# Recommendation tower: an eleventh 1,000-row table looked up by one-hot products from the third unit on, and ids brought in batches to a ring

### What is the reference?

```python
e = jnp.stack([tbl_0[ids[:, 0]], ..., tbl_25[ids[:, 25]]], axis=1)   # (2048, 26, 128)
T = jnp.concatenate([r_dense[:, None, :], e], axis=1)                # (2048, 27, 128)
Z = jnp.einsum('bnd,bmd->bnm', T, T)
z = Z[:, iu0, iu1]                                                   # pairs n < m: 351 values
h = jnp.concatenate([z, r_dense], axis=1)                            # 479
h = jnp.maximum(h @ W_top1 + b_top1, 0.0)                            # 512
h = jnp.maximum(h @ W_top2 + b_top2, 0.0)                            # 256
y = h @ W_top3                                                       # 1
```

### What was edited?

From the third unit on (`ADDED = 2`) one more 1,000-row table is looked up by one-hot products instead of by gathers. It is loaded into the place of `w2`, converted and split during the second unit, and `w2` is loaded after that. From then on a round of each tile holds one table less. The ids are no longer loaded once a unit and made relative by ScalarE: they come in batches of three tables to a ring of nine places, and VectorE compares them with full row numbers, made once by GpSimd (`numbers`). The order of tables and of raw loads at the start changes, with three tables read unsplit in the first unit as before. The pacing of the gathers is adapted.

```diff
-ONEHOT = 10
+ONEHOT = 11
...
+    added = [f for f in small if f not in onehot and any(r[0] == f + 1 and len(r) > 1 for r in rounds)][-1]
+    return onehot + [added], rounds, [[n for n in r if n != added + 1] for r in rounds]
...
-    LOOKS_FIRST = ((1, 0), (3, 2), (5, 4), (6, 7), (8,), (9,))
-    LOOKS = ((0, 2), (4, 6), (7, 8), (9, 1), (3,), (5,))
-    WHOLE = (1, 3, 5)
+    LOOKS_FIRST = ((7, 0), (8, 1), (9, 2), (3, 4), (5,), (6,))
+    LOOKS_SECOND = ((0, 1), (2, 3), (4, 5), (6, 7), (8,), (9,))
+    LOOKS = ((0, 1), (2, 3), (4, 5), (6, 7), (8, 9), (10,))
+    FEW = 10
+    ADDED = 2
+    WHOLE = (7, 8, 9)
+    LATE = 10
+    BATCH = 3
+    BATCHES = 3
...
-        ids_near = sb("ids_near", [P, 2, K, Q], F16)
+        ids_near = sb("ids_near", [P, BATCHES * BATCH, Q], F16)
+        numbers = sb("numbers", [P, CH], F32)
...
+        raw += [table_at(w2[:].rearrange("p c f -> p (c f)"), 0)]
...
         def looks(u):
-            return LOOKS if u else LOOKS_FIRST
+            return LOOKS_FIRST if u == 0 else LOOKS_SECOND if u < ADDED else LOOKS
+        def rounds_of(u):
+            return rounds_more if u < ADDED else rounds_less
...
+            def load_ids_near(b):
+                first, end = K + BATCH * b, min(K + BATCH * (b + 1), K * UNITS)
+                place = b % BATCHES * BATCH
+                sp.wait_ge(hot_ready, ids_used(b))
+                sp.dma_start(ids_near[:, place:place + end - first], ids_rows.rearrange("u k q -> (u k q)")[first * Q:end * Q]
+                             .rearrange("(o x) -> o x", o=1).to_broadcast([P, (end - first) * Q])
+                             ).then_inc(ids_near_landed[b % BATCHES], 16)
...
                 load_dense(u + 1, 0)
-                if u + 2 < UNITS:
-                    load_ids_near(u + 2)
+                while batch < batches and BATCH * (batch - 2) <= K * u + 2:
+                    load_ids_near(batch)
+                    batch += 1
                 load_dense(u + 1, 1)
+                while batch < batches and BATCH * (batch - 2) <= K * u + 7:
+                    load_ids_near(batch)
+                    batch += 1
...
                 if u == 0:
                     load_pair_weights(1)
+                    sp.wait_ge(lo_ready, lo_count(LATE))
                     sp.dma_start(w2[:], W2.rearrange("(c p) f -> p c f", p=P)).then_inc(weights_landed, 16)
...
+            nc.gpsimd.iota(numbers[:], pattern=[[1, CH]], base=0, channel_multiplier=CH,
+                           allow_small_or_imprecise_dtypes=True).then_inc(numbers_ready, 1)
...
             def compare(u, at):
...
-                    dve.wait_ge(ids_relative, K * (u + 1))
-                if K * u + at >= 2:
-                    dve.wait_ge(hot_looked, K * u + at - 1)
+                    b, place = (K * (u - 1) + at) // BATCH, (K * (u - 1) + at) % (BATCH * BATCHES)
+                    dve.wait_ge(ids_near_landed[b % BATCHES], 16 * (b // BATCHES + 1))
+                    near = ids_near[:VP, place]
+                if count >= 2:
+                    dve.wait_ge(hot_looked, count - 1)
...
-                        eq = nc.vector.tensor_scalar(hot[:VP, at % 2, c], ids_near[:VP, u % 2, k], float(c), None,
-                                                     ALU.is_equal)
+                        number = numbers[:VP, c:c + 1] if u else float(c)
+                        eq = nc.vector.tensor_scalar(hot[:VP, count % 2, c], near, number, None, ALU.is_equal)
...
             compare(2, 1)
+            split(LATE)
             for u in range(1, END):
...
                     gram_out(u, 1, (2, 3))
+                    if u + 1 >= ADDED:
+                        compare(u + 1, 10)
                     compare(u + 2, 0)
...
-            def make_relative(u):
-                act.wait_ge(ids_near_landed[u % 2], 16 * ((u + 1) // 2))
-                nc.scalar.activation(ids_near[:VP, u % 2], ids_near[:VP, u % 2], ACT.Identity,
-                                     bias=minus_row[:VP]).then_inc(ids_relative, K)
...
-            make_relative(2)
+            hi_out(LATE)
...
             def turn(u, l, r):
...
-                for i, n in enumerate(rounds[r]):
+                for i, n in enumerate(rounds_of(u)[r]):
                     mm = pe.transpose(look_ps[:, bank, i * P:(i + 1) * P], rows[:, l, place[n], :], ident[:])
```

More of the change, by code:

```diff
@@ L25, in plan @@
     small = [f for f in range(nt) if table_rows[f] == least]
-    first = ONEHOT - 7
+    first = ONEHOT - 8
     onehot = sorted(small[-7:] + small[:first])
@@ L35, in plan @@
             runs.append([n])
-    return onehot, runs[1:] + runs[:1]
+    rounds = runs[1:] + runs[:1]
+    added = [f for f in small if f not in onehot and any(r[0] == f + 1 and len(r) > 1 for r in rounds)][-1]
+    return onehot + [added], rounds, [[n for n in r if n != added + 1] for r in rounds]
 def pair_weight_pieces(nv, half, per_chunk):
@@ L79, in dlrm_tower @@
     K = ONEHOT
-    LOOKS_FIRST = ((1, 0), (3, 2), (5, 4), (6, 7), (8,), (9,))
-    LOOKS = ((0, 2), (4, 6), (7, 8), (9, 1), (3,), (5,))
-    WHOLE = (1, 3, 5)
-    LEADING = (0, 1, 2, 3, 4, 6, 5, 7, 8, 9)
+    LOOKS_FIRST = ((7, 0), (8, 1), (9, 2), (3, 4), (5,), (6,))
[5 more added lines that the diff above has]
+    LATE = 10
+    LEADING = (0, 7, 1, 8, 2, 3, 9, 4, 5, 6, 10)
+    BATCH = 3
+    BATCHES = 3
     IDS_PLACE = 7
-    onehot, rounds = plan([t.shape[0] for t in tables])
+    onehot, rounds_more, rounds_less = plan([t.shape[0] for t in tables])
+    rounds = rounds_more
     NR = len(rounds)
@@ L95, in dlrm_tower @@
     VP16 = VP // 16 * 16
-    assert VP * CH == V and VP <= P and V <= 2048 and D == P and F1C == 4 and F2C == 2 and K % 2 == 0
+    assert VP * CH == V and VP <= P and V <= 2048 and D == P and F1C == 4 and F2C == 2 and K == FEW + 1
     assert NV % 2 == 1 and MC * PC == NV and KP <= P and 18 * NV <= 500 and dense_round == NR - 1
@@ L138, in dlrm_tower @@
         spare = T[:, 2].rearrange("p q n -> p (q n)")
+        ids_first = spare[:, P * NV - NT:].bitcast(I32)
         ids_hot = spare[:, 2 * CH * D:2 * CH * D + K * (TILES - 1) + P]
@@ L150, in dlrm_tower @@
                      table_at(h1[:].rearrange("p f q -> p (f q)"), 0)]
-        in_turn = [k for k in range(K) if k not in WHOLE]
-        raw = [whole_raw[WHOLE.index(k)] if k in WHOLE else raw_slots[in_turn.index(k) % len(raw_slots)] for k in range(K)]
+        in_turn = [k for k in range(FEW) if k not in WHOLE]
+        raw = [whole_raw[WHOLE.index(k)] if k in WHOLE else raw_slots[in_turn.index(k) % len(raw_slots)] for k in range(FEW)]
+        raw += [table_at(w2[:].rearrange("p c f -> p (c f)"), 0)]
+        ids_near_end = dense[:].rearrange("p a q -> p (a q)").bitcast(F16)[:, 0:2 * Q].rearrange("p (k q) -> p k q", k=2)
         look_ps = psum("look_ps", [P, RING, 512], F32)
@@ L164, in dlrm_tower @@
         ids_rows_stored = sem("ids_rows_stored")
-        ids_near_landed = [sem(f"ids_near_landed{i}") for i in range(2)]
+        ids_near_landed = [sem(f"ids_near_landed{i}") for i in range(BATCHES)]
         raw_landed = [sem(f"raw_landed{k}") for k in range(K)]
@@ L176, in dlrm_tower @@
         minus_row_ready = sem("minus_row_ready")
+        numbers_ready = sem("numbers_ready")
         zeros_ready = sem("zeros_ready")
@@ L214, in looks, with rows_count, hands_before @@
         def looks(u):
-            return LOOKS if u else LOOKS_FIRST
+            return LOOKS_FIRST if u == 0 else LOOKS_SECOND if u < ADDED else LOOKS
+        def rounds_of(u):
+            return rounds_more if u < ADDED else rounds_less
+        def rows_count(u, r):
+            return 16 * sum(len(rounds_of(v)[r]) - (r == dense_round) for v in range(u + 1))
+        def hands_before(u):
+            return FEW * u if u <= ADDED else FEW * ADDED + K * (u - ADDED)
         def by_steps(u, at):
@@ L222, in dlrm_tower, with in_order, by_table, ids_used @@
         looked_first = [k for g in LOOKS_FIRST for k in g]
-        looked = [k for g in LOOKS for k in g]
+        def in_order(u):
+            return [k for g in looks(u) for k in g]
         def look_count(u, k):
-            return K * u + (looked if u else looked_first).index(k) + 1
+            return hands_before(u) + in_order(u).index(k) + 1
+        def by_table(ks):
+            return sorted(ks, key=lambda k: onehot[k])
+        def ids_used(b):
+            if b < BATCHES:
+                return max(look_count(0, k) for k in range(BATCH * b, min(BATCH * (b + 1), FEW - 2)))
+            u, at = (BATCH * (b - BATCHES + 1) - 1) // K + 1, (BATCH * (b - BATCHES + 1) - 1) % K
+            return min(hands_before(u) + at + 1, hands_before(u + 1))
         def hi_count(k):
@@ L233, in lo_count @@
         def lo_count(k):
-            return looked.index(k) + 1
+            return k + 1
         def first_half(u):
@@ L260, in dlrm_tower @@
         use_of = {key: i for i, key in enumerate(order)}
-        assert NR == 5 and K == 10 and len(use_of) == len(order) == UNITS * (len(LOOKS) + 2 * NR)
```

(94 more changed lines are left out.)

11 lines of the change are left out of this document (3 added, 8 removed).

### Where does the old version spend its time?

How to read it: one execution, slowest core, us unless ns; L and a number is a source line. 1 busy time by engine, 2 the same in 40 slices (tenths; PEclk the granted TensorE clock), 3 DMA queues, 4 the chain that set the end, 5 groups by cost and what they waited for, 6 DMA issues and landing times.

```text
span 355.1 us, 9682 instructions
## 1 busy us (share of the span) xinstructions
PE 344.5 (97%) x4055; PEld 321.5 (91%) x4055; DVE 230.6 (65%) x534; ACT 172.3 (49%) x220; POOL 247.6 (70%) x263
## 2 busy tenths in 40 slices
PE   6998899989999999999999999999999999999997
PEld 4898799989999999999999999999999999988896
DVE  4679797978456766777559585668568585534121
ACT  5568735643465146461564335562463625354511
POOL 6777777777777777777777777777777777777000
PEclk9699999999999999999999999999999999999999
DMA  7997243255325522265223642255222622253330
GB/s 200 276 262 210 67 137 88 75 148 160 119 61 137 174 56 61 55 149 165 55 61 94 163 111 58 56 136 177 53 61 72 152 70 52 71 142 83 67 48 17
DMA packets 45877, 39.06 MB, mean 110 GB/s; under 512 B 32931, under 2 KB 39114, under 8 KB 45835
## 3 DMA queue, kind: packets, MB, share of 16 engines
q1 hardware_dynamic: 36014, 21.40, 22.6%
q0 software_dynamic: 8192, 16.79, 18.2%
q10 hardware_dynamic: 1628, 0.25, 0.5%
HBM read 32.40 MB, written 6.02 MB: 108 GB/s over the span
## 4 chain that ended last, share of the span: by engine, by line
PE 90%; DVE 3%; ACT 3%; DMA 2%; issue 1%; SPq 1%; DVEq 0%
PE look_ps L826 41%; PE gram_ps L858 15%; PE mlp_ps L878 14%; PE look_ps L836 7%; PE mlp_ps L888 6%; PE look_ps L817 4%; DMA w<-in_tbl_dram 2%; ACT T L684 2%; DVE hot L520 1%; PE look_ps L900 1%; PE look_ps L922 1%; ACT T L672 1%; DVE hot L516 1%; PE gram_ps L900 1%; PE mlp_ps L900 1%
## 5 line engine op out<-in xcount | busy, mean ns | idle before, releaser
L480 POOL DMA_INDIRECT rows<-in_tbl_dram,ids_all x240 | 230.6, 961 | 74.2 <-issue 66.4
L826 PE MATMUL look_ps<-hot,tab_hi 125*128 125x256 f32 x616 | 153.7, 290 | 3.4 <-DVE hot L520 1.0
L826 PE MATMUL look_ps<-hot,tab_lo 125*128 125x256 f32 x616 | 149.2, 282 | 0.0
L826 PEld LDWEIGHTS look_ps<-hot,tab_hi 125*128 125x128 f32 x616 | 117.5, 191 | 6.1 <-issue 1.9
L826 PEld LDWEIGHTS look_ps<-hot,tab_lo 125*128 125x128 f32 x616 | 117.7, 191 | 0.1
L516 DVE TENSOR_TENSOR hot<-ids_near,gram_ps 125x2048 fp32r<-125x2048 f16 x40 | 90.2, 2285 | 40.7 <-PE look_ps L826 39.6
L684 ACT COPY T<-look_ps 128x384 f32<-128x384 f32 (+1 forms) x80 | 78.8, 1099 | 16.8 <-PE look_ps L836 16.8
L676 ACT COPY T<-look_ps 128x512 f32<-128x512 f32 x32 | 38.3, 1198 | 98.9 <-PE look_ps L826 58.8
L520 DVE TENSOR_SCALAR hot<-ids_near 125x256 fp32r<-125x256 f16 x320 | 75.1, 306 | 14.1 <-PE look_ps L826 6.9
L858 PEld LDWEIGHTS gram_ps<-T 128*54 128x54 f32 x2048 | 53.9, 130 | 6.9 <-ACT T L684 2.3
L858 PE MATMUL gram_ps<-T 128*54 128x54 f32 x2048 | 57.7, 214 | 1.2 <-ACT T L672 0.9
(11 more groups left out here) (77 smaller groups left out, 162.1 us busy)
## 6 DMA issues: line engine op xcount, KB each, us to landing
dots<-gram SPq DMA_DIRECT2D x28, 182.2 KB
ids_near<-ids_rows SPq DMA_DIRECT2D x7, 640.0 KB, 5.2
rows<-in_tbl_dram,ids_all POOLq DMA_INDIRECT x240, 2.5
T<-in_tbl_dram SPq DMA_DIRECT2D x4, 448.0 KB
pairs<-dots SPq DMA_DIRECT2D x14, 117.0 KB
gram<-in_tbl_dram SPq DMA_DIRECT2D x3, 448.0 KB
rows<-in_r_dense_dram SPq DMA_DIRECT2D x16, 64.0 KB
pairs<-dots SPq DMA_DIRECT2D x7, 104.0 KB
```

What stands on the lines that cost most here:

```text
L480: pool.indirect_dma_start(rows[:, t % 2, place[n], :], None, tables[n - 1], bass.IndirectOffsetOnAxis(ap=index[:, n - 1:n].bitcast(U32), a ...
L826: mm = pe.matmul(dst, w[:VP, k, c], hot[:VP, slot, c], start=(c == 0 and half == 0), stop=(c == CH - 1 and half == 1))
```

### How long did it take before?

| | before |
|---|---|
| median of 3 runs | 356.02 us (355.48 to 357.74) |
| profiled execution, its own time | 356.92 us |
| span of the profiled execution | 355.1 us |
| TensorE products busy (PE) | 344.5 us, 97% |
| VectorE busy (DVE) | 230.6 us, 65% |
| ScalarE busy (ACT) | 172.3 us, 49% |
| GpSimd busy (POOL), of it gathers | 247.6 us, 70%; 230.6 + 16.1 us |
| chain that ended last, by engine | PE 90%, DVE 3%, ACT 3%, DMA 2% |
| chain, the lookups' products (L826) | 41% |
| chain, the turning of gathered rows (L836) | 7% |
| mean granted clock of TensorE | 0.99 |

### What did the forecast say?

The prediction took TensorE to bound the steady units. From 356.0 us it added 10.7 us for the table's products less the turns and took off 0.2 us at the start: 366.5 us, range 363.4 to 370.0.

### Faster or slower?

The edit cost 7.8% of the run time.

| | before | changed |
|---|---|---|
| median | 355.99 us (354.74 to 363.56, 10 runs) | 383.81 us (382.42 to 385.02, 10 runs) |
| ratio | | 1.078, 95% interval 1.075 to 1.081 |
| span of the profiled execution | 355.1 us | 382.7 us |

The account below looks back on a forecast made before the run.

Parts of the forecast that it names:

- The steady state is bound by TensorE: Steady units: TensorE, busy 40.00 of 40 us, alone sets the time, so relieving GpSimd and ScalarE brings the end no nearer.
- The table costs 2.0 us of products for a unit: Units three to eight: six tables add 12.0 us on TensorE, twelve turned row blocks less save 1.3, net 10.7 us.
- It still keeps up: Steady units: VectorE gets one more comparison of 2.29 us, about 30 us in a unit of some 43, without falling behind.
- Short waits for the batches of ids and a lighter start: Second and third unit's id waits against less ScalarE work at the start: nearly cancelling, 0.2 us left as a gain.
- The other side: Start: new table order and shorter ids' way win back 7.3 us of TensorE idle, giving 359.4 us; within 1%, chance 0.04.

### Why the prediction failed: right direction, and 17 of 27.8 us missing

Predicted was 366.5 us (363.4 to 370.0), measured 383.81 us; "slower" was right, the size was not.

**The steady state is bound by TensorE, and an added table there is paid in full.** Right. A steady unit (the repeating work on two tiles, from the third of eight units on) grew from 40.96 to 43.55 us, although GpSimd's busy time in it fell from 31.21 to 28.35 us and ScalarE's from 19.83 to 17.46 us. With the table gathered as before ScalarE had as little to do, 17.50 us, and a unit took 40.97 us: its relief brought nothing.

**The table costs 2.0 us of products for a unit less 0.2 us of turns, 10.7 us in all.** The products held: 16 of them at 0.12 us are 1.92 us, net 10.2 us. But with the table gathered as before and everything else of the change kept, the kernel took 370.02 us, 13.8 us less than the changed one, or 15.0 us once each is set against its own runs of before. The traces make it 15.6 us, six units of 2.6 us, when two waits for ids that only that kernel has are taken off. The 5 us between 10.2 and 15.6 us are the next point.

**"It still keeps up": VectorE has 30 us of work in a unit of 43, so its comparison of 2.3 us is hidden.** This step failed. VectorE's work was near the forecast, 31.50 us of a unit of 43.56. But the busy share is not the question; the order in a unit is. `hot`, which holds the result of a comparison until TensorE has used it, has two buffers, so the comparison for a third table starts when the first has been looked up. It takes 2.30 us and one lookup takes 1.92 us. Two lookups in a row find both buffers filled; the change puts three in a row. TensorE was idle for 0.63 us before the third, and that lookup took 2.15 us and not 1.92 us: about 0.86 us in each unit, six times 5 us. In the kernel with a batch of ids loaded earlier (next point) the lone lookup was moved behind three rounds of turns: a unit took 43.04 us, TensorE was busy for 42.96 us of it, and the kernel took 374.11 us and not 378.12 us.

**Short waits for the batches of ids and a lighter start nearly cancel, with 0.2 us left as a gain.** This step failed most: the start lost 11.7 us, 7.7 us by a late batch of ids and 3.95 us by longer comparisons. The prediction named waits for batches but gave them no price, and it did not have the longer comparisons at all:

- SyncE's queue, which issues the ids, took its loads in order here. In the ring of nine places the batch for tables 5 to 7 of the third unit can't be loaded before its place is free, and by then a shuffle of the dot products (out to DRAM and back) and thirteen loads of weights stood ahead. It was issued at 89.68 us. VectorE waited 4.42 us and TensorE 4.91 us. The granted clock was 0.79 from 90 to 100 us and 0.74 from 100 to 105 us, a mix of the 1.2 and 2.4 GHz levels: behind the idle time the products came every 0.21 us for some 5.7 us, which took another 2.8 us. With the batch issued ahead of the weights the kernel took 378.12 us: 6.9 us came back (5.7 us by the two medians alone), and the clock stayed at 1.00. The Trainium skill, "TensorE: Matmul & The Clock Gate", section "Why this matters for your kernels", warns that an idle gap between bursts of matmuls brings the lower clock back; the trace agrees, with 4.91 us of idle ahead of products at 0.21 us.
- The comparison's second operand moved from a constant in the instruction to a number in SBUF, and its median went from 282 to 343 ns. That is about 0.5 us for the eight of a table, in a unit where VectorE had no room: it was busy 30.51 of 35 us from 25 to 60 us before. The kernel before with this operand alone took 360.60 us, 3.4 us more, and its second unit's dot products began at 79.33 us, against 75.45 us before and 79.40 us in the changed kernel. In the kernel with the batch early and the lookup moved, constants in the second unit shortened the stretch from TensorE's lookup at 34 to 36 us to those dot products from 45.29 to 41.58 us (41.38 us in the kernel before). The Trainium skill, "VectorE: DVE Perf Modes", section "Scalar operands", says that the operand can be a constant or one value per partition. In these runs the two forms differ by 61 ns in duration.

**The other side, that the start wins back 7.3 us, to 359.4 us.** It did the reverse: by the second unit's dot products the start had lost 3.95 us.

The main causes, by the start times of the dot products in the two traces: 15.9 us for the table in six units (10.2 us products less turns, the rest mainly the wait before the third lookup in a row), 7.7 us for the late batch and the lower clock after it, 3.95 us for the longer comparisons in the second unit. This is 27.6 us, the difference of the spans; the 15.9 us are what the other two leave of it. Each of the three was changed by an experiment and moved the time: by 15.0, 6.9 and 3.4 us against the runs of before, each good to about 1 us. With the batch early, the lookup moved and constants in the second unit the kernel took 371.71 us, 15.7 us over the kernel before. The table's products less the turns are 10.2 us of that. The remaining 5 us were not taken apart by an experiment; in the traces 1.6 us of them lie ahead of the second unit's dot products (77.09 and 75.45 us), 1.0 us between these and those of the unit's second tile (24.90 and 23.89 us), where comparisons with numbers are in the chain, and about 0.36 us in each of the six units.

### What carries over to other kernels?

Where one engine is full, price a change that hands it more work by its products, and then look at each place where its helpers' slack ends: how many uses follow each other against the number of buffers, and whether the producer's time for one is longer than the consumer's. A ring that is smaller than the block it replaces needs its loads issued later, so write down for each what stands ahead of it in the same queue. And count what a wait of TensorE can bring with it: here 4.91 us of idle were followed by another 2.8 us at the lower clock.

### What did the runs show of the hardware that I had not expected?

- Comparing 125 x 256 fp16 values took VectorE a median of 281 to 283 ns with a constant and 341 to 343 ns with a number from SBUF, in kernels with and without the ring. Eight chunks in one instruction against numbers in PSUM took 2,287 ns before and 2,286 ns in the changed kernel.
- After 4.91 us of idle TensorE's products of 256 columns came every 0.213 us for 5.7 us, then every 0.12 us again. The kernel with the table gathered as before stood for 4.23 us at the same place and then had 0.21 us between products for 3.4 us, from 97.68 to 101.05 us.
- One gather on GpSimd, with a median of 0.94 us in every kernel, is recorded with 10.64 us in the changed kernel (from 31.31 us) and with 8.97 us (from 30.52 us) in the kernel before with numbers from SBUF. TensorE in these kernels later stood 2.67 and 2.92 us for gathered rows. In the other kernels with changes the longest gather took 2.13 to 4.12 us and TensorE had no such wait; with the batch early the second unit's dot products began at 79.32 us all the same. What caused the long gather stays open.
